# Context product at even times only, even tokens in front of odd ones, and the rows' squares summed by ScalarE

## The diff under test

Since ctx[2s+1] = a ctx[2s] + y[2s+1], the gate's input at an odd time is (Wy + Wc) y[2s+1] + a Wc ctx[2s], and at an even time Wy y[2s] + Wc ctx[2s]. The context product is formed for the 256 even times of a tile alone; the products of y are formed for even times with Wy and for odd times with `wboth` = Wy + Wc, which is summed and split when the weights are loaded. For contiguous operands the host stores each tile's even tokens in front of its odd ones; y, the traces and the gate stay in the order of time, so the instructions that go between the two orders read or write with a stride of two. ScalarE copies the context product out of PSUM (`keep`, for the odd times times a), VectorE adds it to the product of y (`add_ctx`), and ScalarE's Tanh reads that sum in place of PSUM. In the layer norm ScalarE sums the squares of each row tile (`sum_squares`), and VectorE multiplies by gamma (`scale`) in place of statistics, aggregation and centring. Some buffers are shared that were apart (h1 with tr1, h1s with part of cts).

```diff
+HALF = N // 2
+EVEN, ODD = slice(0, N, 2), slice(1, N, 2)
...
-    out_v = out.rearrange("b (t j p) e -> (b t) j p e", p=P, j=KT)
+    out_v = out.rearrange("b (t h p two) e -> (b t) two h p e", p=P, h=KT // 2, two=2)
...
+        wboth = sb("wboth", [P, KT, 2, E], F32R)
...
-        cts = sb("cts", [P, KT + 2, 2, N], F32R)
-        h1s = sb("h1s", [P, 2, N], F32R)
+        cts = sb("cts", [P, KT, 2, N], F32R)
+        ctx_even = cts[:, 0:2].rearrange("p a h n -> p (a h n)").rearrange("p (c h n) -> p c h n", c=KT, h=2)
+        h1s = cts[:, 2]
...
+        def gate_bank(n, o):
+            return psB[:, LAST_BANK[o]] if isinstance(n, int) and n == TILES - 1 else psA[:, o]
+
+        def ctx_bank(n, o):
+            if isinstance(n, int) and n == 0:
+                return psB[:, o % 2]
+            if isinstance(n, int) and n == TILES - 1:
+                return psB[:, LAST_BANK[o + 1]] if o + 1 < KT else psA[:, 0]
+            return psB[:, KT - 1 - o % 2]
...
-            def gate_of_y(o):
-                for k in range(KT):
-                    split_mm(psA[:, o], cols(wg, k, o), pair(ys, k), k == 0, False)
-
-            def gate_of_ctx(n, o):
+            def ctx_product(n, o):
                 for i, k in enumerate(CTX_ORDER):
                     if o == 0:
                         need(pe, ctx_lo, n * KT + i + 1)
-                    m = split_mm(psA[:, o], cols(wg, KT + k, o), pair(cts, k), False, i == KT - 1)
+                    m = split_mm(ctx_bank(n, o)[:, :HALF], cols(wg, KT + k, o), pair(ctx_even, k), i == 0, i == KT - 1)
+                m.then_inc(q_mm, 1)
+
+            def even_product(n, o):
+                for k in range(KT):
+                    split_mm(gate_bank(n, o)[:, :HALF], cols(wg, k, o), [ys[:, k, h, :HALF] for h in (HI, LO)],
+                             k == 0, k == KT - 1)
+
+            def odd_product(n, o):
+                for k in range(KT):
+                    m = split_mm(gate_bank(n, o)[:, HALF:], cols(wboth, k, o), [ys[:, k, h, HALF:] for h in (HI, LO)],
+                                 k == 0, k == KT - 1)
                 m.then_inc(g_mm, 1)
 
             def gate_layer(n):
                 for o in range(KT):
-                    need(pe, ln_centred, (n - 1) * KT + o + 1)
-                    gate_of_y(o)
-                    gate_of_ctx(n, o)
+                    if o == 1:
+                        need(pe, mod_sum, n + 1)
+                    if o >= 2:
+                        need(pe, q_kept, n * KT + o - 1)
+                    ctx_product(n, o)
+                    need(pe, ln_scaled, (n - 1) * KT + o + 1)
+                    even_product(n, o)
+                    odd_product(n, o)
...
+                pe.wait_ge(both_lo, KT)
...
-                    act.activation(cts[:, c, HI], tr0[:, c % 2], ACT.Copy).then_inc(ctx_hi, 1)
+                    act.activation(ctx_even[:, c, HI], tr0[:, c % 2, EVEN], ACT.Copy).then_inc(ctx_hi, 1)
...
+            def keep(n, o):
+
+                need(act, q_mm, n * KT + o + 1)
+                product = ctx_bank(n, o)[:, :HALF]
+                if o < 2:
+                    need(act, sg_lo, n * KT)
+                    act.activation(th[:, o, EVEN], product, ACT.Copy)
+                    act.activation(th[:, o, ODD], product, ACT.Identity, scale=decay[:, 0:1]).then_inc(q_kept, 1)
+                else:
+                    need(act, g_sum, n * KT)
+                    act.activation(kept[:, o - 2], product, ACT.Copy).then_inc(q_kept, 1)
+
+            def gate(n, o):
+                need(act, g_sum, n * KT + o + 1)
+                act.activation(th[:, o % 2], th[:, o % 2], ACT.Tanh, bias=half_b[:, V_BG + o:V_BG + o + 1], scale=0.5)\
+                   .then_inc(g_th, 1)
 
...
+            def sum_squares(n, rows=KT):
+
+                need(act, sg_raw, n * KT + KT)
+                for j in range(rows):
+                    need(act, ln_rstd, n * KT)
+                    need(act, o_mm, n * KT + j + 1)
+                    act.activation(soma[:, j], psA[:, j], ACT.Square, scale=E ** -0.5, accum_out=mean_sq[:, j:j + 1])\
+                       .then_inc(ln_squared, 1)
...
             def gates(n, late_x=None):
-                need(act, sg_lo, n * KT)
-                for o in range(KT):
-                    need(act, g_mm, n * KT + o + 1)
-                    if o >= 2:
-                        need(act, blended, n * KT + o - 1)
-                    act.activation(th[:, o % 2], psA[:, o], ACT.Tanh, bias=half_b[:, V_BG + o:V_BG + o + 1], scale=0.5)\
-                       .then_inc(g_th, 1)
-                    if o >= 1:
-                        split_blend(n, o - 1)
-                    if o == 1 and late_x is not None:
-                        split_x(late_x)
+                gate(n, 0)
+                keep(n, 2)
+                gate(n, 1)
+                keep(n, 3)
+                split_blend(n, 0)
+                if late_x is not None:
+                    split_x(late_x)
+                gate(n, 2)
+                split_blend(n, 1)
+                gate(n, 3)
+                split_blend(n, 2)
                 split_blend(n, KT - 1)
...
                     split_x(n + 1)
+                    keep(n, 0)
+                    keep(n, 1)
                     gates(n)
                 make_y(n + 1, b_next)
                 temporal_gates(n, beside=n + 1)
                 hidden(n + 1)
                 split_ctx(n + 1, (2, 3))
+                sum_squares(n)
                 modulation(n + 1)
...
+            def add_weights(k):
+
+                of_y, _, _ = staged(AT_G + k)
+                of_ctx, _, _ = staged(AT_G + KT + k)
+                dve.wait_ge(w_hi, AT_G + KT + k + 1)
+                dve.tensor_tensor(of_ctx, of_ctx, of_y, ALU.add).then_inc(both_sum, 1)
+
+            def low_both(k):
+                buf, _, _ = staged(AT_G + KT + k)
+                dve.wait_ge(both_hi, k + 1)
+                minus(wboth[:, k, LO], buf, wboth[:, k, HI]).then_inc(both_lo, 1)
+
+            def add_ctx(n, o):
+
+                need(dve, g_mm, n * KT + o + 1)
+                need(dve, q_kept, n * KT + o + 1)
+                bank = gate_bank(n, o)
+                if o < 2:
+                    times = timed(th[:, o])
+                    dve.tensor_tensor(times, apart(bank), times, ALU.add).then_inc(g_sum, 1)
+                else:
+                    need(dve, blended, n * KT + o - 1)
+                    dve.tensor_tensor(th[:, o % 2, EVEN], bank[:, :HALF], kept[:, o - 2], ALU.add)
+                    stt(th[:, o % 2, ODD], kept[:, o - 2], decay[:, 0:1], bank[:, HALF:], ALU.mult, ALU.add)\
+                        .then_inc(g_sum, 1)
+
...
-                    minus(ys[:, o, LO], y[:, o], ys[:, o, HI]).then_inc(y_lo, 1)
+                    minus(apart(ys[:, o, LO]), timed(y[:, o]), apart(ys[:, o, HI])).then_inc(y_lo, 1)
...
-                    minus(cts[:, c, LO], tr0[:, c % 2], cts[:, c, HI]).then_inc(ctx_lo, 1)
+                    minus(ctx_even[:, c, LO], tr0[:, c % 2, EVEN], ctx_even[:, c, HI]).then_inc(ctx_lo, 1)
...
+                add_ctx(n, 0)
...
+                    if c + 1 < KT:
+                        add_ctx(n, c + 1)
                     dve.wait_ge(trace, base + D + D + 1)
                     dve.tensor_tensor(tr0[:, s], tr0[:, s], tr1[:], ALU.add).then_inc(blended, 1)
...
             def norm(n, last=False, first=False):
-                def stats_of(j):
-                    need(dve, o_mm, n * KT + j + 1)
-                    dve.bn_stats(stats[:, j], psA[:, j]).then_inc(ln_stats, 1)
-
-                def aggregate(j):
-
-                    dve.bn_aggr(mv[:, j], stats[:, j]).then_inc(ln_mv, 1)
-
-                def centre(j):
-                    need(dve, ln_mv, n * KT + j + 1)
-                    stt(normed[:, j % 2], psA[:, j], mv[:, j, 0:1], gamma_b[:], ALU.subtract, ALU.mult)\
-                        .then_inc(ln_centred, 1)
+                def scale(j):
+                    need(dve, ln_squared, n * KT + j + 1)
+                    if j >= 2:
+                        need(dve, result, n * KT + j - 1)
+                    dve.tensor_tensor(normed[:, j % 2], psA[:, j], gamma_b[:], ALU.mult).then_inc(ln_scaled, 1)
 
                 def finish(j):
...
-                stats_of(0)
-                for j in range(1, KT):
-                    if j == 2 and not first:
-                        modulation(n + 1)
-                    need(dve, ln_stats, n * KT + j)
-                    stats_of(j)
-                    aggregate(j - 1)
-                    if j >= 3:
-                        need(dve, result, n * KT + j - 2)
-                    centre(j - 1)
-                    if j == 2:
-                        finish(0)
-                need(dve, ln_stats, n * KT + KT)
+                scale(0)
+                scale(1)
+                finish(0)
+                if not first:
+                    modulation(n + 1)
+                scale(2)
                 finish(1)
```

(145 more changed lines are left out.)

89 lines of the change are left out of this document (42 added, 47 removed).

## The computation

```python
x = x + einsum(x, W_subject[b]) + bias          # layer 0, called y in the kernel
ctx = causal_ema(y, tau_ctx)                     # ctx[t] = a * ctx[t-1] + y[t]
wg = sigmoid(concat([y, ctx]) @ Wg.T + bg)       # the gate layer
gated = y * wg
h1 = gelu(y @ Wn1.T + bn1)
mod = 0.5 + sigmoid(h1 @ Wn2.T + bn2)            # D = 2 rows
traces = causal_ema(gated * mod[d], tau[d])      # d = 0, 1
temporal = sum_d traces[d] * softmax(blend)[d]
gate = sigmoid(temporal @ Wtemp.T + btemp)
soma = gelu(y @ Wsoma.T + bsoma)
out = (soma * gate) @ Wout.T
result = y + layernorm(out) * gamma + beta
```

## Where the time went without the edit

| | before |
|---|---|
| median of 3 runs | 560.53 us (560.39 to 560.82) |
| the profiled execution: its time, its span | 560.62 us, 558.4 us |
| TensorE matmul busy | 553.0 us (99%), 2450 instructions |
| VectorE busy | 489.2 us (88%), 746 instructions |
| ScalarE busy | 227.2 us (41%) |
| GpSimd busy | 76.8 us (14%) |
| mean granted clock of TensorE | 0.999 |
| VectorE's row statistics, 31 of 689 ns, and their aggregation, 31 of 167 ns | 21.4 us and 5.2 us |
| low parts of the context on VectorE, in a group of 64 with the low parts of the blend, 792 ns | 50.5 us |

### Profiler output for the unedited kernel

The page is one execution under the profiler, slowest core; times in us unless marked ns, Lnnn a source line. Parts: engine busy times, 40 slices in busy tenths (PEclk is TensorE's granted clock), DMA queues, the critical chain, the costliest instruction groups (busy, mean ns, idle before and its releaser), DMA issues.

```text
span 558.4 us, 7059 instructions
## 1 busy us (share of the span) xinstructions
PE 553.0 (99%) x2450; PEld 458.3 (82%) x2450; DVE 489.2 (88%) x746; ACT 227.2 (41%) x383; POOL 76.8 (14%) x101
## 2 busy tenths in 40 slices
PE   9999999999999999999999999999999999999996
PEld 7888888888888888888888888888888888888885
DVE  6799999898998979899897996979969799699976
ACT  6886544213533135341444115441163421623251
POOL 0000023100240004200052000520005100051002
PEclk9999999999999999999999999999999999999999
DMA  7843120413013400243002240021400311005102
GB/s 239 277 135 87 38 76 0 138 27 102 0 40 113 113 0 0 75 150 98 16 1 90 62 113 1 1 113 38 113 0 0 114 38 39 0 1 151 39 0 75
DMA packets 32634, 37.86 MB, mean 68 GB/s; under 512 B 2770, under 2 KB 19666, under 8 KB 32610
## 3 DMA queue, kind: packets, MB, share of 16 engines
q1 hardware_dynamic: 32178, 37.14, 22.1%
q10 hardware_dynamic: 432, 0.41, 0.2%
HBM read 20.73 MB, written 8.42 MB: 52 GB/s over the span
## 4 chain that ended last, share of the span: by engine, by line
PE 99%; POOLq 0%; ACT 0%; DVE 0%; DVEq 0%; issue 0%; POOL 0%
PE psA L324 15%; PE psA L323 15%; PE psA L325 15%; PE psB L325 12%; PE psB L323 12%; PE psB L324 12%; PE psA L500 5%; PE psA L499 5%; PE psA L503 5%; PE psA L587 1%; PE psB L347 1%; PE psB L348 0%; PE psA L531 0%; PE psB L351 0%; PE psA L528 0%; PE psA L527 0%
## 5 line engine op out<-in xcount | busy, mean ns | idle before, releaser
L913 POOL TENSOR_TENSOR res<-res,beta_b 128x512 f32<-128x512 f32 x28 | 51.3, 1863 | 384.7 <-DVE xs_sgs L956 384.7
L1098 DVE TENSOR_TENSOR_SCAN tr<-decay,tr_last,tr 128x512 f32<-128x512 f32 x64 | 78.5, 1269 | 0.0
L712 ACT ACTIVATE cts<-tr 128x512 fp32r<-128x512 f32 x32 | 20.3, 633 | 97.0 <-DVE tr L1105 96.8
L956 DVE TENSOR_TENSOR cts<-tr,cts 128x512 fp32r<-128x512 f32 x64 | 50.5, 792 | 5.6 <-ACT cts L712 5.6
L1034 DVE TENSOR_TENSOR_SCAN tr<-decay,ctx_last,y 128x512 f32<-128x512 f32 x32 | 53.4, 1709 | 0.0
L737 ACT ACTIVATE th<-psA,half_b 128x512 f32<-128x512 f32 x24 | 16.5, 689 | 80.3 <-PE psA L325 80.3
L953 DVE SCALAR_TENSOR_TENSOR tr<-th,blend,mod 128x512 f32<-128x512 f32 x64 | 45.3, 749 | 1.1
L325 PE MATMUL psB<-xs_sgs,wl 128*128 128x512 f32 x116 | 45.1, 389 | 0.0
L323 PE MATMUL psB<-xs_sgs,wl 128*128 128x512 f32 x116 | 45.1, 389 | 0.0
L324 PE MATMUL psB<-xs_sgs,wl 128*128 128x512 f32 x116 | 45.1, 389 | 0.0
L323 PE MATMUL psB<-ys,wsoma 128*128 128x512 f32 x112 | 43.6, 389 | 0.0
(11 more groups left out here) (211 smaller groups left out, 1263.7 us busy)
## 6 DMA issues: line engine op xcount, KB each, us to landing
res<-normed SPq DMA_DIRECT2D x64, 128.0 KB, 2.7
out<-res SPq DMA_DIRECT2D x31, 256.0 KB, 2.0
xraw<-in_x_t SPq DMA_DIRECT2D x7, 1024.0 KB, 5.4
mod<-mod_rows SPq DMA_DIRECT2D x8, 512.0 KB, 3.4
res<-in_w_g SPq DMA_DIRECT2D x4, 256.0 KB, 4.7
res<-in_w_temp SPq DMA_DIRECT2D x4, 256.0 KB, 3.6
xraw<-in_w_out SPq DMA_DIRECT2D x4, 256.0 KB, 3.6
xraw<-in_w_subj SPq DMA_DIRECT2D x1, 1024.0 KB, 5.3
```

Source lines behind the costliest of these rows:

```text
L712: act.activation(cts[:, tr_slot(c), HI], tr0[:, c % 2], ACT.Copy).then_inc(bl_hi, 1)
L913: pool.tensor_tensor(res[:, j], res[:, j], beta_b[:], ALU.add).then_inc(res_beta, 1)
L956: return dve.tensor_tensor(dst, a, bits(hi), ALU.subtract)
L1098: dve.tensor_tensor_scan(buf, decay[:, 1 + d:2 + d].to_broadcast([P, N]), buf, tr_last[:, d, c:c + 1], ALU.mult, ALU.add).then_inc(trace, 1)
```

## Timing with the edit

The kernel now needs 4.2% more time.

| | before | after |
|---|---|---|
| median | 560.67 us | 584.17 us (583.52 to 585.65, 4 runs) |
| ratio, 95% interval | | 1.0423 (1.0403 to 1.0444) |
| span of the profiled execution | 558.4 us | 581.3 us |
| TensorE matmul busy | 553.0 us (99%) | 536.8 us (92%), 2834 instructions |
| VectorE busy | 489.2 us (88%) | 483.3 us (83%), 740 instructions |

The kernel is 4.2% slower, although TensorE and VectorE are both less busy. The narrow products cost what the forecast took the earlier trace rows: on TensorE's timeline of after, six of them follow each other at 0.12 us.

A forecast was written before the change was run, and what follows sets the result against it. TensorE bounded the kernel before; after the change VectorE's ordered chain, with TensorE's output and soma layers behind it, would. Steady steps win 5.5 us, the weight-change step loses about 1, the prologue some: about 4.5 us faster, 556 us (546 to 567).

The forecast's parts named there:

- the narrow products save 4.4 us a tile: TensorE's gate layer: 96 wide products, 21.7 us, become 144 narrow ones, 17.3 us, 4.4 us less in each of eight tiles.
- a chain with little slack: VectorE's ordered chain, low parts of x to first gate product, 41.0 us; the loop has some 4.7 us of slack.
- the additions stay cheap: VectorE's four additions per tile: two of about 0.65 us, two of two halves at 0.42 us, 3.0 us in all.
- ScalarE's squares lie off the path: Layer norm: statistics taken from VectorE lie behind the chain, where VectorE waits for TensorE anyway, so they give little.
- eight new VectorE operations on weights in the prologue cost some of the first tile's gain: Prologue: eight added VectorE operations on weights cost some of the first tile's gain; no separate size given.
- The sum: Whole kernel: steady-step gains, the weight-change loss and the prologue cost together give about 4.5 us.
- The forecast's worst case: Strided reads and PSUM additions take 1 us or more each, chain passes slack by 1 us a step, prologue adds 5.5: 570 us.
- Five steady steps win about 1.1 us each: Steady steps of the loop: five of them gain about 1.1 us each, 5.5 us together.
- The step with the weight change: The loop step where weights change loses about 1 us, since the low parts of x stand inside its chain.

## Afterwards

### Why the prediction was wrong

The forecast was 556 us, 4.5 us faster, with 546 to 567; the time is 584.17 us, 4.2% slower.

**The main cause.** TensorE was no longer the bound. VectorE's ordered chain of a step (low parts of x, turning, traces, low parts of y, context scans, first gate product), with TensorE's output and soma layers in series behind it, sets the step; the four additions of the context product per tile went into this chain. With the additions taken out (and with them two of ScalarE's six copies a tile; the context is then missing from the gate) the kernel took 554.9 us, 29.3 us less than the kernel after and 1.0% less than before. With additions of the same shapes put back on VectorE, but off the path through ScalarE, it took 576.4 us. So most of these 29.3 us are VectorE's own time, 2.7 us a tile from start to start, and what TensorE's waits behind it do to its clock.

**What held.** That the narrow products save 4.4 us a tile: in a steady step TensorE's gate layer took 17.3 us in place of 21.8. That a chain with little slack would eat this: the forecast put it at 41.0 - 2.5 + 3.6 = 42.1 us, and 42.18 us was measured, with 2.7 us of additions and 0.7 us more of waits for Tanh. That a steady step would then win 1.1 us: in step 5, where the clock stayed up, it takes 67.36 us against 68.45. That the additions stay cheap: those of 512 elements took 677 ns, reading and writing SBUF with a stride of two and reading PSUM, and an addition of contiguous operands in SBUF took 683 ns in the same trace, so the stride cost nothing. The Trainium skill (VectorE: DVE Perf Modes, the section on the TRN2 errata) gives (N + 151) / 0.96 ns for a float32 addition, 691 ns at 512 elements; the trace is 2% below it. That ScalarE's squares lie off the path: with VectorE's statistics put back the kernel took 583.4 us, no difference that the runs can tell.

**Where it failed, first: "eight new VectorE operations on weights in the prologue cost some of the first tile's gain".** The sum took the start and the first tile together as about nothing. They were the largest part of the failure: from the start of the first gate layer to that of the second TensorE took 85.72 us in place of 68.45, 17.3 of the 22.9 us by which the span grew. There was no gain in the first tile: its gate layer took 26.96 us in place of 21.76, with waits of 1.0 us, 3.1 us (for the summed weights) and, at its end, 3.2 us, and its temporal layer 20.57 us in place of 10.88, with a wait of 6.6 us and the lower clock behind it. VectorE came to the low parts of x of the second tile 5.46 us later. The forecast's worst case had 5.5 us for this, but that is luck in part, since without the sums VectorE still came 2.55 us late, behind ScalarE's copies. In the first tile every engine's order counts. The summed weights also held the DMA queue, so the modulation rows came late (a wait of 2.56 us); without the sums the kernel took 579.5 us. The third gate now waits for an addition, so ScalarE took up the slices of Wout only behind it and held the next high part for 2.68 us; with three slices moved ahead of that gate VectorE's first step (from its low parts of x to the next ones) took 3.0 us less and the kernel 579.9 us. With the additions taken out, which ends this wait too, VectorE's first step took 68.4 us in place of 75.6.

**Second: "Five steady steps win about 1.1 us each".** This took TensorE's rate behind a wait as unchanged. In each of these five steps TensorE stood still for 2.6 us in front of the output layer, and in three of them (2, 4 and 6) its granted clock then fell to the lower level for some 3.5 us (0.57 as the mean of 2 us in step 4), with 512 columns at 0.43 us in place of 0.227; steps 2 and 4 took 68.9 us, more than before. Step 1, at the full clock, lost 0.5 us with a wait of 1.44 us for the modulation rows. Together the five lost 0.5 us on TensorE in place of winning 5.5. Before, TensorE never waited in these steps and its clock was full. With ten matmuls that nobody reads in that wait, steps 2, 4 and 5 took 67.35 to 67.38 us and the kernel 580.8 us. The Trainium skill (TensorE: Matmul & The Clock Gate, What's actually happening) says that an array which has been idle runs at 1.2 GHz until it has been busy again; the trace agrees in part, as the clock fell behind three of the five waits of 2.6 us and not behind the other two. With the additions taken out these waits were 1.2 to 1.4 us, and the clock stayed full behind all five.

**Third, smaller.** The step with the weight change lost 2.6 us (about 1 was forecast): TensorE waited 4.14 us for the low parts of x, and the subject layer behind this wait took 13.6 us in place of 10.9, at the lower clock. The last tile, from its gate layer to the end, lost 2.6 us, which the sum had left out: it has the same additions in its chain, and with them taken out this stretch took 57.8 us, against 61.9 with them and 59.3 before. The forecast's worst case, 570 us, assumed additions of 1 us or more; they stayed at their price, and the time still went past it, by the first step and the clock.

The runs above undo one thing each and their gains overlap; they are not a sum. ScalarE's copies of the context product were not taken out by themselves. That the additions can be had without VectorE's chain was not tried.

### What to carry to other kernels

Work taken from the busiest engine is worth no more than the slack of the next loop: measure that loop from mark to mark (here 4.7 us of 68.45), and charge every operation that the change puts into it before counting what the busy engine saves. Here TensorE, busy for 99%, kept its full clock; once it waited in each step, its rate behind the wait had to be priced too. Price the first tile by itself, with the order of each engine and of the DMA queue: here it lost 17.3 us, and no steady step lost more than 0.5. Take the marks on the engine that never waits, as marks on one that is catching up hide a part of the loss.

### What the hardware showed that I had not expected

Waits of nearly the same length end differently. A wait of 2.59 us in front of the output layer left the clock full in step 1 (matmuls 0.33 us and then 0.23 apart) and one of 2.59 us in step 2 did not (0.43). The spread of the runs goes with the clock: with the slices of Wout moved ahead of the third gate, four runs of one kernel span 6.5 us, at mean clocks of 0.969 to 0.982, and the longest run has the lowest clock, while all runs of before, whose TensorE hardly waits, lie within 0.8 us (560.39 to 561.18).
